# Layer 0 attention: q and k turned once per batch after the norm and kept as stacked rows in DRAM, instead of a stage and a turn per quad of heads

### What does this kernel compute?

```python
def _L0_attn_ref(hidden_states, Wqkv, q_ln_w, q_ln_b, k_ln_w, k_ln_b, Wout):
    qkv = jnp.einsum('bsd,ed->bse', hidden_states, Wqkv)
    qkv = jnp.clip(qkv, -CLIP_QKV, CLIP_QKV)
    q, k, v = jnp.split(qkv, [D_MODEL, 2 * D_MODEL], axis=-1)
    q = _layer_norm(q, q_ln_w, q_ln_b)          # over all 512 features, with weight and bias
    k = _layer_norm(k, k_ln_w, k_ln_b)
    ...                                         # reshape to (B, S, 32 heads, 16)
    scores = jnp.einsum('bqhd,bkhd->bhqk', q, k) * scale
    scores = scores + slopes[None, :, None, None] * rel[None, None]
    scores = jnp.where(causal[None, None], scores, jnp.float32(-1e+30))
    probs = jax.nn.softmax(scores, axis=-1)
    out = jnp.einsum('bhqk,bkhd->bqhd', probs, v).reshape(B, S, D_MODEL)
    return jnp.einsum('bsd,ed->bse', out, Wout)
...
x = L0_attn_hidden_states
xn = _layernorm(x, axis=-1)
s = _L0_attn_ref(xn, ...)
g = _silu(_L0_ffn_ref(xn, ...))     # quantised gate, up and down, 1792 wide
x = x + s * g
...                                 # layer 1: attention with rope, a feed-forward with binarised weights
```

### What does the change do?

q and k are normalised by ScalarE in one instruction (mean and reciprocal deviation, both per token). TensorE turns them right then, in four blocks per batch (q and k, two each, of two times 128 features), inside the projection stage; the last two blocks are turned in steps 0 and 1 of the main loop. After the turn a feature is a partition, and VectorE applies the norm's weight and bias there per partition while it reads PSUM. ScalarE makes the high part, GpSimd the low part, and both are stored to a DRAM tensor whose rows are features. For each octet of heads eight DMAs, issued four steps ahead of use, load these rows into `qkT` so that high and low parts are stacked on partitions as the scores want them (the rows of W are permuted on the host for that). The stage, the turns of quads and the copies of turned quads out of PSUM are gone, and so are the weight and bias broadcast over partitions. The ring of raw weight buffers is 8 deep instead of 4, the order of the first stage is new, and in the main loop the output turn and projection pieces stand one place later and SiLU at the head of a step instead of at its end.

```diff
-WR = 4
+WR = 8
...
-        where = ((s, 1), (s, 2), (s + 1, 0), (s + 1, 1)) if b < B - 1 else ((NS + 2, 2),) * 4
+        where = ((s, 2), (s + 1, 0), (s + 1, 1), (s + 1, 2)) if b < B - 1 else ((NS + 2, 2),) * 4
...
+            if s < 2 and p == 2:
+                put_other(at, ("R", B - 1, (1, s), 0))
+            if p == (0 if s == NS + 2 else 2) and s % 4 == 2 and s >= 6:
                 put_other(at, ("OT", (s - 6) // 4, 0, 0))
-            if s < NS and s % 2 == 0 and p < 2 and s // 2 + 1 < NQ:
...
-        lnw = over("lnw", [P, 4, D], f_at)
+        full = over("full", [P, 2, 2 * S], f_at)
+        qs_l = over("qs_l", [P, 2, 2 * S], f_at + 4 * S * 4, F32R)
...
-        qT = sb("qT", [P, 2, 2, S], F32R)
-        kT = sb("kT", [P, 2, 2, S], F32R)
+        qkT = sb("qkT", [P, 2, 2, PAIRS, S], F32R)
...
-        inv_slope = sb("inv_slope", [P, D])
-        qk_st, qk_mv, qk_ve, qk_rs = sb("qk_st", [P, 4, 6]), sb("qk_mv", [P, 4, 2]), sb("qk_ve", [P, 4]), sb("qk_rs", [P, 4])
+        qs_h = sb("qs_h", [P, 2, 2 * S], F32R)
...
-        qk = sb("qk", [P, 2, SK, D])
-        q_stage = sb("q_stage", [P, SK, OCT, PK, DH0])
-        k_stage = sb("k_stage", [P, SK, OCT, PK, DH0])
...
-            FIRST += [("P", b * SK + j, c) for c in range(3) for j in range(SK)]
-        FIRST = FIRST[:-4] + [("Q", 0, 0), ("K", 0, 0)] + FIRST[-4:]
+            FIRST += [("P", b * SK + j, 0) for j in range(SK)]
+            if b:
+                FIRST += [("R", b - 1, (1, kk)) for kk in range(2)]
+            FIRST += [("P", b * SK + j, c) for c in (1, 2) for j in range(SK)]
+            FIRST += [("R", b, (0, kk)) for kk in range(2)]
...
-            def store_qk(b):
-                for j in range(SK):
-                    t = b * SK + j
-                    for c, x in enumerate((qf, kf)):
-                        sp.wait_ge(biased, 4 * b + 2 * c + j + 1)
-                        sp.dma_start(d["qk"][b, :, c, j, :], x[:, j, :]).then_inc(qk_stored[c][j], 16)
-
-            def load_qk(b):
-                for stored in qk_stored[0] + qk_stored[1]:
-                    sp.wait_ge(stored, 16 * (b + 1))
-                if b >= 1:
-                    sp.wait_ge(st_lo, 4 * NO * b)
-                    sp.wait_ge(st_hi, 4 * NO * b)
-                sp.dma_start(qk[:, :, :, :], d["qk"][b, :, :, :, :]).then_inc(qk_loaded, 16)
+            def store_qk(b, c, kk):
+                r = 4 * b + 2 * c + kk
+                for hl, (src, signal, stored) in enumerate(((qs_h, qs_hi, hi_stored), (qs_l, qs_lo, lo_stored))):
+                    sp.wait_ge(signal, r + 1)
+                    sp.dma_start(d["qs"][b, 2 * kk:2 * kk + 2, c, hl, :, :].rearrange("k p n -> p k n"),
+                                 src[:, kk, :].bitcast(F32).rearrange("p (k n) -> p k n", k=2)).then_inc(stored[kk], 16)
+
+            def load_octet(n):
+                b, o, at = n // NO, n % NO, n % 2
+                for stored in (hi_stored[o // 2], lo_stored[o // 2]):
+                    sp.wait_ge(stored, 16 * (2 * b + 2))
+                if n >= 2:
+                    sp.wait_ge(s_done, PAIRS * (n - 1))
+                else:
+                    sp.wait_ge(w_lo, len(BY_POOL))
+                    sp.wait_ge(wq_lo, len(BY_DVE))
+                for e in range(2):
+                    rows = slice(e * DH0 * PAIRS, (e + 1) * DH0 * PAIRS)
+                    for hl in range(2):
+                        to = slice(64 * e + 32 * hl, 64 * e + 32 * hl + 32)
+                        q = d["qs"][b, o, 0, hl, rows, :].rearrange("(d m) n -> d (m n)", m=PAIRS).unsqueeze(1)
+                        sp.dma_start(qkT[to, at, 0, :, :].bitcast(F32).rearrange("p m n -> p (m n)"),
+                                     bcast(q, [DH0, 2, PAIRS * S])).then_inc(octet_loaded[at], 16)
+                        k = d["qs"][b, o, 1, :, rows, :].rearrange("r (d m) n -> d r (m n)", m=PAIRS)
+                        sp.dma_start(qkT[to, at, 1, :, :].bitcast(F32).rearrange("p m n -> p (m n)"),
+                                     k).then_inc(octet_loaded[at], 16)
 
             load_x(0)
...
@@ -485,33 +496,35 @@
             load_w(2)
             load_w(3)
             load_x(2)
+            sp.dma_start(lnv[:, :, :], d["lnv"]).then_inc(const_loaded, 16)
+            for n in range(4, 8):
+                load_w(n)
             load_x(3)
-            load_w(4)
-            load_w(5)
             load_x(4)
-            load_w(6)
-            load_w(7)
-            sp.dma_start(lnw[:, :, :], d["lnw"].partition_broadcast(P)).then_inc(const_loaded, 16)
-            sp.dma_start(inv_slope[:, :], d["inv_slope"].partition_broadcast(P)).then_inc(const_loaded, 16)
             for n in range(8, 12):
                 load_w(n)
             load_x(5)
             for n in range(12, 16):
                 load_w(n)
-            sp.dma_start(rel[:, :], d["rel"]).then_inc(rel_loaded, 16)
+            load_x(6)
+            load_x(7)
             load_z(0)
             load_raw_w(0)
             load_s(0)
-            store_qk(0)
-            load_x(6)
-            load_x(7)
-            load_qk(0)
-            store_qk(1)
-            store_qk(2)
-            load_z(1)
-            load_raw_w(1)
-            load_s(1)
-            store_qk(3)
+            sp.dma_start(rel[:, :], d["rel"]).then_inc(rel_loaded, 16)
+            for b in range(B):
+                if b:
+                    store_qk(b - 1, 1, 0)
+                    store_qk(b - 1, 1, 1)
+                if b == 2:
+                    load_octet(0)
+                    load_octet(1)
+                    load_z(1)
+                if b == 3:
+                    load_raw_w(1)
+                    load_s(1)
+                store_qk(b, 0, 0)
+                store_qk(b, 0, 1)
             for s, slot in enumerate(PLAN):
                 for p in range(3):
                     for op, j in DEQUANT.get(3 * s + p, ()):
@@ -526,8 +539,10 @@
                             _, b, j = use
                             sp.wait_ge(s_copied, SK * b + j + 1)
...
-                    if s % 16 == 9 and p == 2 and s // 16 + 1 < B:
-                        load_qk(s // 16 + 1)
+                        elif use[0] == "R":
+                            store_qk(use[1], *use[2])
+                    if s % 4 == 0 and s >= 4 and p == 0 and s // 4 + 1 < NOC:
+                        load_octet(s // 4 + 1)
...
-            def turn_quad(n, c):
-                out = bank(("QK"[c], n, 0))
-                stage = (q_stage, k_stage)[c]
-                if c == 0:
-                    pe.wait_ge(st_hi, 4 * (n // 2) + 4)
-                    pe.wait_ge(st_lo, 4 * (n // 2) + 4)
-                for m in range(2):
+            def turn_block(b, c, kk):
+                out = bank(("R", b, (c, kk)))
+                x = (qf, kf)[c]
+                pe.wait_ge(normed, 4 * b + 2 * c + 2)
+                for k in range(2):
                     for j in range(SK):
-                        h = 4 * (n % 2) + 2 * m
-                        last = pe.transpose(out[:, m * S + j * P:m * S + (j + 1) * P],
-                                            stage[:, j, h:h + 2, :, :].rearrange("p h a e -> p (h a e)"), ident[:, :])
+                        at = (2 * kk + k) * P
+                        last = pe.transpose(out[:, k * S + j * P:k * S + (j + 1) * P], x[:, j, at:at + P], ident[:, :])
                 last.then_inc(gp_full, 1)
 
             def gate_up(kind, it, half, part):
@@ -617,25 +629,26 @@
...
             def scores(i):
-                n, m = i // 2, i % 2
-                pe.wait_ge(qT_done, n + 1)
-                pe.wait_ge(kT_done, n + 1)
+                at, m = i // PAIRS % 2, i % PAIRS
+                if m == 0:
+                    pe.wait_ge(octet_loaded[at], 16 * 8 * (i // (2 * PAIRS) + 1))
                 if i >= 1:
                     pe.wait_ge(masked, 4 * i)
                 else:
                     pe.wait_ge(ln.lo, NT)
                 for j in range(SK):
                     for e in range(2):
-                        last = pe.matmul(s_ps[:, e, j * S:(j + 1) * S], qT[64 * e:64 * e + 64, n % 2, m, j * P:(j + 1) * P],
-                                         kT[64 * e:64 * e + 64, n % 2, m, :], start=True, stop=True)
+                        r = slice(64 * e, 64 * e + 64)
+                        last = pe.matmul(s_ps[:, e, j * S:(j + 1) * S], qkT[r, at, 0, m, j * P:(j + 1) * P],
+                                         qkT[r, at, 1, m, :], start=True, stop=True)
...
+                    if 3 * b + c + 2 < NT:
+                        ln.pe_turn(pe, 3 * b + c + 2)
+                    if c == 0 and b:
+                        turn_block(b - 1, 1, 0)
+                        turn_block(b - 1, 1, 1)
+                turn_block(b, 0, 0)
+                turn_block(b, 0, 1)
             for s in range(NS + 3):
...
-            def scale(b, c, j):
-                n = 4 * b + 2 * c + j
+            def normalise(b, c, j):
```

(228 more changed lines are left out.)

103 lines of the change are left out of this document (8 added, 95 removed).

### Where does the old version spend its time?

The page is one execution under the profiler, slowest core; times in us unless marked ns, Lnnn a source line. Parts: engine busy times, 40 slices in busy tenths (PEclk is TensorE's granted clock), DMA queues, the critical chain, the costliest instruction groups (busy, mean ns, idle before and its releaser), DMA issues.

```text
span 1285.9 us, 20490 instructions
## 1 busy us (share of the span) xinstructions
PE 1171.8 (91%) x7000; PEld 945.8 (74%) x7000; DVE 861.5 (67%) x2371; ACT 636.8 (50%) x1535; POOL 626.7 (49%) x480
## 2 busy tenths in 40 slices
PE   6878889899999998946899999999999999999998
PEld 4766667677777776734778888888888888887886
DVE  7965465646465745557677767767677676777777
ACT  3325657466566655521544454543544445454443
POOL 5776764537345734034564453453644626336251
PEclk9989999999999999976999999999999999999999
DMA  6522331224032310043011020110301102002021
GB/s 215 178 90 91 123 123 67 87 79 128 30 108 82 108 60 31 2 180 129 25 50 33 9 74 1 42 42 1 83 1 33 51 1 75 9 17 67 1 83 66
DMA packets 35766, 85.92 MB, mean 67 GB/s; under 512 B 3664, under 2 KB 4304, under 8 KB 35024
## 3 DMA queue, kind: packets, MB, share of 16 engines
q1 hardware_dynamic: 35664, 84.62, 20.4%
HBM read 74.12 MB, written 10.49 MB: 66 GB/s over the span
## 4 chain that ended last, share of the span: by engine, by line
PE 31%; DVE 8%; ACT 5%; POOL 4%; issue 3%; DMA 2%; DVEq 0%; ACTq 0%; POOLq 0%
PE c_gp L144 7%; PE c_gp L146 7%; PE c_gp L145 7%; ACT c_pr L1480 4%; DVE c_cross L1576 3%; PE c_gp L1420 3%; POOL c_w_l L1718 2%; DMA c_w_raw<-in_w 2%; PE c_s_ps L1393 2%; PE c_t_ps L1410 2%; DVE c_p_l L1615 1%; PE c_gp L1424 1%; DVE c_pr L1608 1%; DVE c_q_rot L1583 1%; POOL c_q_rot L1728 1%
## 5 line engine op out<-in xcount | busy, mean ns | idle before, releaser
L144 PE MATMUL c_gp<-xnT_h,c_w_h 128*128 128x512 f32 x384 | 155.9, 406 | 9.1 <-POOL c_w_l L1718 9.1
L893 DVE TENSOR_TENSOR a_pT_l<-a_t_ps,a_pT_h 128x384 f16<-128x384 f32 x128 | 71.1, 556 | 123.8 <-ACT a_pT_h L736 121.5
L146 PE MATMUL c_gp<-xnT_h,c_w_l 128*128 128x512 f32 x384 | 152.7, 398 | 0.0
L145 PE MATMUL c_gp<-xnT_l,c_w_h 128*128 128x512 f32 x384 | 152.7, 398 | 0.0
L1718 POOL TENSOR_TENSOR c_w_l<-c_w_raw,c_w_h 128x512 fp32r<-128x512 f32 x80 | 103.8, 1303 | 72.6 <-ACT c_w_h L1455 72.6
L1480 ACT ACTIVATE c_pr<-c_pr,c_negm 128x128 f32<-128x128 f32 (+1 forms) x256 | 113.0, 443 | 40.7 <-DVE c_negm L1598 40.4
L1728 POOL TENSOR_TENSOR c_q_rot<-c_q_rot,c_cross 128x512 f32<-128x512 f32 x64 | 82.9, 1295 | 81.9 <-DVE c_q_rot L1583 81.8
L730 ACT ACTIVATE a_pr<-a_pr,a_negm 128x128 f32<-128x128 f32 (+1 forms) x256 | 98.2, 448 | 42.7 <-DVE a_negm L887 42.5
L1576 DVE TENSOR_TENSOR c_cross<-c_gp,c_sin 64x512 f32<-64x512 f32 x160 | 110.2, 689 | 4.1 <-PE c_gp L146 0.5
L144 PE MATMUL c_gp<-c_w_h,c_oT_h 128*128 128x512 f32 x256 | 105.0, 410 | 8.3 <-DVE c_v_l L1587 8.1
L736 ACT CAST a_pT_h<-a_t_ps 128x384 f16<-128x384 f32 x128 | 60.4, 472 | 90.8 <-PE a_t_ps L646 90.7
(11 more groups left out here) (182 smaller groups left out, 3277.9 us busy)
## 6 DMA issues: line engine op xcount, KB each, us to landing
c_w_raw<-in_w SPq DMA_DIRECT2D x80, 256.0 KB, 2.7
a_raw_z<-in_gu_z SPq DMA_DIRECT2D x14, 512.0 KB, 3.7
a_raw_w<-in_gu_w SPq DMA_DIRECT2D x14, 512.0 KB, 3.7
a_raw_s<-in_gu_s SPq DMA_DIRECT2D x14, 512.0 KB, 3.7
a_qk<-qk SPq DMA_DIRECT2D x4, 1024.0 KB, 5.0
a_raw_z<-in_dn_z SPq DMA_DIRECT2D x7, 512.0 KB, 3.6
a_raw_w<-in_dn_w SPq DMA_DIRECT2D x7, 512.0 KB, 3.9
a_raw_s<-in_dn_s SPq DMA_DIRECT2D x7, 512.0 KB, 3.6
```

Source lines behind the costliest of these rows:

```text
L144: pe.matmul(out, lh, rh, start=(k == ks[0]), stop=False)
L145: pe.matmul(out, lh, rl, start=False, stop=False)
L146: last = pe.matmul(out, ll, rh, start=False, stop=(k == ks[-1]))
```

### How fast was the old version?

| | before |
|---|---|
| device time, median of 3 | 1289.37 us (1287.02 to 1290.8) |
| profiled execution, own time | 1287.69 us |
| its span in the profile | 1285.9 us |
| PE busy | 1171.8 us (91%) |
| DVE busy | 861.5 us (67%) |
| ACT busy | 636.8 us (50%) |
| POOL busy | 626.7 us (49%) |
| mean granted TensorE clock | 0.973 |
| DMA | 85.92 MB, mean 67 GB/s |

### Faster or slower?

Change in run time: -2.6%.

The changed kernel takes 1256.55 us in the median (1252.84 to 1257.08) against 1289.2 us for the kernel before (median of four now), a ratio of 0.9742, 95% interval [0.9718, 0.9766]: 32.7 us faster. In the profiles the span falls by 30.8 us, from 1285.9 to 1255.1 us.

The account below looks back on a forecast made before the run. The prediction took TensorE to set the pace of layer 0's main loop: 1289.4 - 23 (turns) - 21 (waits) + 9 (coming back) = 1254 us, with the projection stage even and layer 1 untouched; range 1238 to 1272 us.

Parts of the forecast that it names:

- 35 were forecast: Layer 0 main loop: predicted to gain about 35 us in all.
- The TensorE time of 60 turns: Layer 0 main loop: 60 fewer turns of four on PE, 0.38 us each, save 23 us.
- The waits for the stage and for banks: Main loop: PE's waits for POOL's stage (7.1, 10.5 us) and a bank (3.7 us) go, saving 21 us.
- What comes back: Main loop: shorter even steps expose waits before turns of probabilities, on products and output turns; 9 us lost, a guess.
- The first stage, said to be even: Projection stage: PE's 14 added blocks (5 us) and changes on POOL, DVE and weight loading net to no change.
- the fear that GpSimd's chain would lengthen: Projections: POOL's longer chain costs 20 us, loop gives back all but 15, making 1294 us; slower had chance 0.04.
- The DRAM round trip: Main loop: an octet's load has four steps to land, DMA engines 23% busy, so it should be hidden.

### Why was the prediction right in the sum, and where its steps missed?

The prediction was 1254 us and the time is 1256.55 us. That they lie so close is luck. At an unchanged place of the SiLU the loop gained 44.6 us where 35 were forecast, and the first stage gave 6 us where none were; the SiLU's move, which was not in the sum, took 19 to 21 us back.

**The main cause.** The kernel is faster because the turns of quads left the main loop, and with them the stage that fed them. The turns and the rest were told apart by putting 62 turns of a constant tile back while the SiLUs stood at the end of a step. That kernel took 1253.9 us, the one without the turns 1237.3 us, and the kernel before 1288 us. So TensorE's turns are worth 16.6 us, and the rest 34 us: 27.1 in the loop (429.3 to 402.2) and 5.6 in the first stage (scores from 96.7 instead of 102.3 us). In the loop the waits for the stage, 17.7 us, are the largest part that the profile names; how much the copies of turned quads and the later place of the output pieces add was not run. Together these are about 51 us. The changed kernel shows only 32.7 of them, because it also moved the SiLU ahead of the exponentials, which costs 19 us.

**The TensorE time of 60 turns, said to be 23 us: right as busy time, 6 us too large as time.** With the turns put back PE was busy 22.1 us longer. As time it was worth 16.6 us, since part of it had filled waits (idle time 18.9 us with the turns, 23.5 without).

**The waits for the stage and for banks, said to be 21 us: gone, and too small as a term.** The 17.7 us of waits for the stage's low part and 3.7 us for a bank vanished, as said. But other waits of 4.4 us and 1.7 us went as well, and so did stretches of slow clock. From the kernel before to the one with 62 turns and the SiLUs at the end, the loop went from 429.3 to 402.2 us. Of these 27.1 us, 18.4 are idle time and 8.7 are busy time for as many turns, at a granted clock of 1.00 instead of 0.98. The prediction priced a wait at its own length; the stretch at 1.2 GHz that follows some waits comes on top. In the kernel before the longest wait for the stage, 4.84 us, ended at 117.36 us, and the 3 us behind it have a granted clock of 0.50:

```profile
117.36:120.36 3.00, 3.00 (x9) 2.55 (x10) 0.69 (x1) 0.00 (x0) 0.00 (x0) 0.50 0.34 127
```

**What comes back, said to be 9 us because even steps get short: the reason held for a part, and the larger cost was not in the sum.** With the SiLUs at the end of a step these waits, before the turns of probabilities, rose from 8.2 us in the kernel before to 23.1. Short even steps are 6.6 us of that: with the 62 turns put back the waits were 16.5 us. The other 8.3 us came with the turns in their places, so short steps are not their cause. The longest wait, 3.59 us, or 4.06 us with the turns put back, shows another: VectorE stood 3.14 and 4.06 us for a load of raw weights just ahead of the low part. In the kernel before it never waited for one in the loop. In the trace that load is late because GpSimd, which frees the buffer of the raw weights, had waited 5.7 and 6.4 us for the stores of the new low parts. What the wait is worth was not run.

The step that failed is that nothing was entered for the SiLU. The prediction said nothing of its move, though the diff shows it. Put back to the end of a step it gave 1237.3 us instead of 1256.55; made alone in the kernel before it gave 1309.16 us instead of 1288.16. In ScalarE's timeline one SiLU and its two table loads take 3.66 us, and behind them come four exponentials and the copy for which VectorE and then TensorE wait. With a copy in place of the SiLU, at the same place and without table loads, the kernel took 1227.99 us. So the table loads ahead of the exponentials carry the cost, and not the place alone; what the place costs without them is not shown, as the copy was not run at the end of a step.

On the price of such a stay the Trainium skill ("ScalarE: Activation LUTs", section "What ACT_TABLE_LOAD costs") puts a switch of tables at about 2.66 us, 1.28 us for the load and the rest a drain. By that two switches would cost 5.3 us, an estimate. This trace has the load at 1.28 us and the next activation 1.29 us after its start, so here two switches cost 2.6 us.

**How the SiLU costs more than its waits.** Moving the SiLU to the end of a step cut idle time in the loop by 6.7 us only (30.2 to 23.5). The other 14.3 us came from the clock: the same 2777 matmuls were busy 361.20 us at 0.99 instead of 375.49 us at 0.95. The changed kernel has nine waits of 1.98 us or more in the loop, and in the 3 us behind eight of them the granted clock is 0.72 or less; with the SiLU at the end of a step there are two, and it is 0.53 and 0.50 behind them. The trace shows one such case: a wait of 2.34 us, then matmuls 0.43 us apart instead of 0.23, and a granted clock of 0.51 over the next 7 us. The Trainium skill ("TensorE: Matmul & The Clock Gate", section "Part 1: The HAM clock gate") says that the clock follows how busy the engine has been of late; this trace agrees, with 0.51 behind the wait and 1.00 once PE had worked again, though one wait of 2.77 us was not followed by it.

**The first stage, said to be even: 6 us shorter.** The scores start at 96.3 instead of 102.3 us. PE's blocks there do cost, busy time rose from 79.8 to 83.0 us; but its idle time fell from 22.5 to 13.3, one wait of 7.4 us for VectorE's clip of q among it. That wait goes back to GpSimd, whose deviation of k stood behind four low parts of the stage and three pieces of a feed-forward weight (72.46 to 83.40 us). The stage is gone, and the fear that GpSimd's chain would lengthen did not come true: it was busy 19.71 us of the stretch from 60 to 90 us, instead of 25.05. With the ring of weight buffers 4 deep the scores start at 96.1 us, so the gain is not the ring's. How it is shared between the new order, the new norm and the missing stage is open.

**The DRAM round trip, said to be hidden: right for the loads.** A load of an octet takes 3.7 us to land in the median, DMA's share of the loop rose from 0.25 to 0.42, and PE has no wait for `qkT` in the loop. The stores are not as well hidden: GpSimd waited 6.4 us in the loop of the changed kernel for those of the new low parts, once, before it made the next weights.

In sum, for the loop: 44.6 us gained at an unchanged place of the SiLU (429.3 to 384.7) against 35 forecast, and 21.0 lost to its move; the first stage gave 6 against none.

### What carries over to other kernels?

Price every moved instruction of a diff, not only the added and removed ones: an activation with a change of table and back is 3.66 us on ScalarE here, and its place in front of or behind the short work that TensorE waits for was worth 19 to 21 us. When PE's waits shrink or grow, compare its busy time for the same instructions and the granted clock of the stretch as well; two thirds of the cost of the SiLU's place stood there and not in the waits. Look also at what stands in the queue of the engine that makes what TensorE waits for: the longest waits left were for a load of weights in front of it. A total that comes out right is no proof of its terms: here a gain of 51 us and a loss of 19 us lay under a forecast of 35.

### What was not expected of the hardware?

Behind waits of 2 to 3 us TensorE was often at its lower clock: of the nine waits of 1.98 to 2.77 us before the turns of probabilities in the changed kernel, seven were followed by turns recorded at 0.87 to 0.88 us, the other two (1.98 and 2.77 us) at 0.52 us. Behind the one of 1.98 us the clock fell a little later (0.72 over the next 3 us), behind the one of 2.77 us it did not. Nearly the same waits in the kernel with the ring of weight buffers 4 deep came out otherwise. Here are the 3 us behind a wait of 2.76 us in the changed kernel, then behind one of 2.75 us at the same turn with the ring 4 deep:

```profile
157.49:160.49 3.00, 3.00 (x11) 2.16 (x12) 1.58 (x9) 1.26 (x4) 2.92 (x2) 0.50 0.99 255
```

```profile
157.26:160.26 3.00, 3.00 (x18) 2.34 (x19) 1.94 (x10) 1.62 (x5) 2.92 (x2) 1.00 0.98 250
```

So the length of the wait alone does not decide it, and what does is open. A kernel can also lose by this with almost no more idle time: the SiLU's move in the kernel before added 4.7 us of idle time in the loop and 13.1 us of busy time.
